# Moving pair products into feature order by ScalarE, VectorE and GpSimd in a DLRM tower on eight cores

## The chip, the cores and the metric

One Trainium2 chip, the same program on 8 cores, each with 256 of the 2048 samples and no traffic between cores. Times are device microseconds of the slowest core. Engines: PE (TensorE), ACT (ScalarE), DVE (VectorE), POOL (GpSimd), SP (queue for plain DMAs).

## The reference, cut to what matters

All in float32. `e` holds 26 gathered embedding rows of 64 per sample, `r_dense_t` 256 dense values.

```python
x = layer_norm(dense_t @ Wd.T, gd, bd)                       # (B, 128)
y = layer_norm(jnp.einsum('bnd,ed->bne', sparse_t, Ws), gs, bs)
y = jnp.einsum('bne,pn->bep', y, Wsi)                        # 26 features mixed to 32
y = jnp.swapaxes(layer_norm(y, gsi, bsi), 1, 2)              # (B, 32, 128)
T = jnp.concatenate([x[:, None, :], y], axis=1)              # (B, 33, 128)
Z = jnp.einsum('bnd,bmd->bnm', T, T)
Zflat = Z[:, TRIL_I, TRIL_J]                                 # 528 products of pairs
out = layer_norm(Zflat @ Wl.T, gl, bl)                       # 512, the first 384 are used
h = jnp.concatenate([z, r_dense_t], axis=1)
h = jnp.maximum(h @ W_top1 + b_top1, 0.0)                    # 512
h = jnp.maximum(h @ W_top2 + b_top2, 0.0)                    # 256
y = h @ W_top3
```

## The kernel before, in words

**Gathers.** GpSimd issues 52 indirect DMAs (L349), each of 128 table rows into `rows`; two streams of samples share a tile, so a tile needs two. From chunk 1 on each is followed by a memset of `spacer` (L356), which waits for the memset before it. Tiles are grouped in chunks 0 to 10, which signal one semaphore each: chunks 0 to 6 hold 2, 2, 3, 3, 3, 4 and 3 tiles, chunk 7 holds 3, chunks 8 to 10 one each. After the gathers GpSimd has nothing more to do.

**Units.** A core's 256 samples make 9 units, 16 samples per stream in units 0 to 6 and 8 in units 7 and 8. Per chunk: `transpose_rows` (L363, PE) to `p_rt`, `copy_rowsT` (ACT), `row_gram` (L373, PE) to `p_q`, `row_variance` (L1047, DVE), `row_rstd` (ACT), `scale_rows` (L1059, DVE). Per unit: `sum_features` (L383, PE), then for each stream h `copy_u` (ACT), `project` (L401, PE), `square` (ACT), `variance` (DVE), `unit_rstd` (ACT), `normalise` (L1074, DVE) into `tx`, `products` (L412, PE), `stage_products` (L785, ACT) into `zst`. `products` takes two samples at a time: 64 columns of weights, 68 moving columns (32 of each sample, and per sample the x column and a column of ones). Of the 4 quarter blocks of the result the two on the diagonal are wanted. Staging takes two ACT instructions.

**Blocks.** Units (0,1), (2,3), (4,5), (6), (7,8) make blocks 0 to 4 of 64, 64, 64, 32 and 32 samples. `merge` (L1085, DVE) folds the wanted half of the symmetric products into 16 slots by a predicated copy. `place_slots` (L426, PE) then multiplies with columns of the identity matrix, 16 matmuls per block (4 sample residues b, 4 groups j of partitions), to bring slot and partition into the layout that the weights `wl` want; a float32 matmul shows as two instructions. `copy_slots` (L1097, DVE) and `copy_last_slots` (L795, ACT) bring them from PSUM to `zs`. `interaction_out` (L449, PE) multiplies `zs` by `wl` in 5 steps m; `out_stats` (DVE), `join_var` (L465, PE), `out_rstd` and `norm_out` (ACT), `transpose_z` (L471, PE), `copy_zT` (ACT) or `scale_zT` (DVE) are the layer norm and the transpose.

**Top layers.** Two groups: blocks 0 and 1 (128 samples), blocks 2 to 4 (128 samples). `dense_part` computes the dense share of layer 1 early into `hpart`. `seed_first` (L496) and `seed_last` (L504) put it back into PSUM by a matmul with the identity, and `layer1` (L516, 4 quarters m) adds to it; then `relu1_*`, `layer2_*`, `relu2_*`, `layer3`, `copy_y`.

**What sets the order.** Each engine runs a list of calls written out by hand: PE from L593 to L739, ACT from L878 to L1035, DVE from L1161 to L1320. An engine takes its list in order and waits on counting semaphores, so a late instruction holds everything behind it on its engine. PSUM has 8 banks; `place_slots` and `interaction_out` of blocks 0 to 4 use `p_m`, `p_m`, `p_rt`, `p_q`, `p_u`, the last three once the chunks and units are through with them:

```python
out_bank = [p_m, p_m, p_rt, p_q, p_u]
```

## Time and profile before

| | |
|---|---|
| median of 3 runs | 124.19 us (124.02 to 124.39) |
| profiled execution, its own time | 123.77 us |
| span of its slowest core (2) | 121.9 us; cores 120.8 to 121.9 |
| busy: PE, PE weight load, DVE, ACT, POOL | 96.6, 66.3, 66.7, 57.6, 78.3 us |
| granted TensorE clock, mean by core | 0.972 to 0.986 |
| chain that ended last | POOL 57%, PE 23%, issue 9%, DMA 6%, DVE 2%, ACT 1% |

The time of an execution is a little longer than its span, which runs from the first to the last instruction. A busy digit is tenths of a slice. The chain is followed back from the last instruction, at each step to what released it.

### The profile page before, as it was taken

To read this page: it belongs to the slowest core of one execution; us is meant where nothing else is said; L and a number is where in the kernel's file an instruction comes from. 1 tells how busy PE (TensorE), PEld (TensorE's weight loads), DVE (VectorE), ACT (ScalarE), POOL (GpSimd) and SP (SyncE) were. 2 spreads that over 40 slices of the span, in tenths; PEclk is the share of its full clock that TensorE was granted. 3 is DMA by queue.
4 is the path that set the end of the run, shared out by engine and by line. 5 is a ranking of instruction groups with operands and counts; after the bars stand their busy time and mean duration, and the time that the engine had idled before them with its cause. 6 is when DMAs were issued, how large, how long until landed. Compare 5 with 4: busy or idle time off the path is not lost.

```text
span 121.9 us, 2461 instructions; the slowest of 8 cores (120.8 to 121.9 us)
## 1 busy us (share of the span) xinstructions
PE 96.6 (79%) x891; PEld 66.3 (54%) x891; DVE 66.7 (55%) x171; ACT 57.6 (47%) x171; POOL 78.3 (64%) x107
## 2 busy tenths in 40 slices
PE   0037167999746997988996699989799999998793
PEld 0026014353532875774545575657496785886792
DVE  0489795761851266166328808828539765564031
ACT  3100231116295865663627637279366667356302
POOL 4177889888889888889888898888890000000000
PEclk9999999999996579999999999999999999999999
DMA  2951291110860611110111011111010000000000
GB/s 68 183 167 22 85 359 46 22 22 11 249 231 18 198 26 22 22 20 18 22 22 20 13 27 22 22 22 26 12 22 11 8 0 0 8 0 5 0 0 0
DMA packets 2974, 6.22 MB, mean 51 GB/s; under 512 B 1233, under 2 KB 1490, under 8 KB 2706
## 3 DMA queue, kind: packets, MB, share of 16 engines
q1 hardware_dynamic: 866, 3.60, 8.9%
q0 software_dynamic: 1664, 1.71, 7.5%
q10 hardware_dynamic: 432, 0.76, 2.2%
q8 instruction: 7, 0.11, 0.4%
q14 instruction: 5, 0.04, 0.1%
HBM read 6.06 MB, written 0.00 MB: 50 GB/s over the span
## 4 chain that ended last, share of the span: by engine, by line
POOL 57%; PE 23%; issue 9%; DMA 6%; DVE 2%; ACT 1%; POOLq 0%
POOL rows L349 38%; POOL spacer L356 19%; DMA rows<-table_in,idx 3%; DMA ids_sb<-ids_in 3%; PE p_z L422 2%; PE p_rt L459 2%; PE p_u L395 2%; PE p_c L410 2%; PE p_m L532 1%; PE p_c L522 1%; PE p_m L522 1%; PE p_z L522 1%; PE p_rt L445 1%; PE p_q L459 1%; PE p_u L459 1%
## 5 line engine op out<-in xcount | busy, mean ns | idle before, releaser
L349 POOL DMA_INDIRECT rows<-table_in,idx x52 | 51.0, 980 | 12.7 <-issue 9.0
L356 POOL MEMSET spacer<- 128x512 f32 x48 | 26.1, 544 | 0.1
L410 PE MATMUL p_c<-usb,wcg 128*128 128x512 f32 (+1 forms) x36 | 19.1, 625 | 2.4 <-ACT usb L760 2.4
L1072 DVE TENSOR_REDUCE cvar<-csq 128x16 f32<-128x512 f32 (+1 forms) x18 | 11.2, 625 | 15.0 <-ACT csq L775 14.7
L395 PE MATMUL p_u<-mix,rows_n 128*128 128x192 f32 (+4 forms) x66 | 11.1, 309 | 4.0 <-DVE rows_n L1063 2.6
L760 ACT ACTIVATE usb<-p_u 64x512 f32<-64x512 f32 (+1 forms) x18 | 9.8, 544 | 8.2 <-PE p_u L395 7.9
L775 ACT ACTIVATE csq<-p_c 128x512 f32<-128x512 f32 (+1 forms) x18 | 9.8, 547 | 7.8 <-PE p_c L410 7.6
L395 PEld LDWEIGHTS p_u<-mix,rows_n 128*128 128x128 f32 x66 | 9.7, 190 | 6.7 <-DVE rows_n L1063 5.3
L1080 DVE TENSOR_TENSOR tx<-p_c,crstd 128x512 f32<-128x512 f32 (+1 forms) x18 | 11.2, 625 | 3.0 <-ACT crstd L783 1.7
L422 PEld LDWEIGHTS p_z<-tx 128*64 128x64 f32 x256 | 10.1, 142 | 3.1 <-issue 1.0
L422 PE MATMUL p_z<-tx 128*64 128x68 f32 x256 | 11.6, 233 | 0.0
L379 PEld LDWEIGHTS p_q<-gram,rowsT 128*128 128x128 f32 x52 | 8.1, 225 | 5.6 <-ACT rowsT L747 5.3
L379 PE MATMUL p_q<-gram,rowsT 128*128 128x128 f32 x52 | 9.9, 328 | 1.3 <-ACT rowsT L747 1.3
L410 PEld LDWEIGHTS p_c<-usb,wcg 128*128 128x128 f32 x36 | 6.0, 203 | 6.3 <-ACT usb L760 3.1
L1052 DVE TENSOR_TENSOR prod<-p_q,rows 128x384 f32<-128x384 f32 (+3 forms) x11 | 5.2, 471 | 6.8 <-PE p_q L379 6.6
L790 ACT ACTIVATE zst<-p_z 128x256 f32<-128x256 f32 (+1 forms) x18 | 6.4, 357 | 4.3 <-PE p_z L422 4.3
L753 ACT ACTIVATE rrstd<-rvar_e 128x6 f32<-128x6 f32 (+3 forms) x11 | 2.2, 204 | 12.3 <-DVE rvar_e L1057 10.4
L369 PEld LDWEIGHTS p_rt<-rows_pack,rows 128*128 128x128 f32 x26 | 3.6, 162 | 5.9 <-DMA rows<-table_in,idx 3.7
L369 PE MATMUL p_rt<-rows_pack,rows 128*128 128x128 f32 x26 | 5.8, 322 | 1.0 <-DMA rows<-table_in,idx 1.0
L595 PE MATMUL p_m<-rows_pack,wc 128*128 128x128 f32 x1 | 0.4, 448 | 7.6 <-DVE wc L1175 7.6
L1063 DVE TENSOR_TENSOR rows_n<-rows,rrstd 128x384 f32<-128x384 f32 (+3 forms) x11 | 5.2, 471 | 1.6 <-ACT rrstd L753 1.0
L588 PE MATMUL p_m<-wl,fold_w 128*64 128x512 f32 x10 | 6.0, 706 | 0.0
(162 smaller groups left out, 152.5 us busy)
## 6 DMA issues: line engine op xcount, KB each, us to landing
wl<-wl_in SPq DMA_DIRECT2D x1, 1280.0 KB
w<-w_in SPq DMA_DIRECT2D x1, 1280.0 KB
rows<-table_in,idx POOLq DMA_INDIRECT x52
w<-w_in SPq DMA_DIRECT2D x1, 512.0 KB
dense_pack<-dense_pack_in SPq DMA_DIRECT2D x1, 384.0 KB
rows_pack<-rows_pack_in ACTq DMA_DIRECT2D x1, 256.0 KB, 3.5
mix_pack<-mix_pack_in ACTq DMA_DIRECT2D x1, 247.0 KB
small_pack<-small_pack_in ACTq DMA_DIRECT2D x1, 238.5 KB
```

Of the source, the lines that this page charges most:

```text
L349: pool.indirect_dma_start(rows[:, t, h, :], None, A["table"], bass.IndirectOffsetOnAxis(ap=idx[:, n:n + 1], axis=0),).then_inc(s_landed[c] ...
L356: pool.memset(spacer[:], 0.0).then_inc(s_space, 1)
L369: last = pe.transpose(p_rt[:, n * P:(n + 1) * P], rows[:, lo + n, :, :].rearrange("p a d -> p (a d)"), ident)
L379: last = pe.matmul(p_q[:, n * P:(n + 1) * P], rowsT[:, n * P:(n + 1) * P], gram[:].rearrange("p a d -> p (a d)"), start=True, stop=True)
L395: last = pe.matmul(p_u[:, (a - FROM[k]) * PROJ:(b + 1 - FROM[k]) * PROJ], rows_n[:, t, :, :].rearrange("p a d -> p (a d)"), mix[:, t % PER ...
L410: pe.matmul(p_c[h][:, 0:w], wcg[:], usb[h][:, 0:w], start=True, stop=True).then_inc(s_c_in, 1)
L422: last = pe.matmul(p_z[h][half:half + 2 * PROJ, at:at + 2 * TW], pair[:, 0:2 * PROJ], pair, start=True, stop=True)
L760: act.activation(usb[h][0:D, 0:w], p_u[D * h:D * h + D, 0:w], ACT.Copy).then_inc(s_u, 1)
L775: act.activation(csq[h][:, 0:size], p_c[h][:, 0:size * PROJ].rearrange("p (a b) -> p a b", b=PROJ), ACT.Square, scale=float(PROJ) ** -0.5) ...
L790: act.activation(zst[:, lo:lo + size // GS, :, 0:PROJ], src[:, :, 0:2 * PROJ].rearrange("p g (a w) -> p g a w", a=2), ACT.Copy)
L1072: dve.tensor_reduce(cvar[h][:, 0:size], csq[h][:, 0:size], AX.X, ALU.add).then_inc(s_cvar, 1)
L1080: dve.tensor_tensor(tx[k % 2][:, half * h:half * h + half, 0:2 * PROJ].rearrange("p n (a w) -> p n a w", a=2), p_c[h][:, 0:size * PROJ].re ...
```

## The change

Blocks 0 to 2: `place_slots` is gone. `move_slots(n, b)` copies from `zst` to `zs` within SBUF, b = 0 and 1 on VectorE, b = 2 and 3 on ScalarE, 4 small copies each of 32 partitions (16x5 or 16x3 elements). Block 3: GpSimd does it for all four b, 16 copies after the gathers, each waiting for the one before it. Block 4 keeps `place_slots` and the two copies from PSUM. `interaction_out` waits for these, and for its bank (`bank_free`). Units 6 to 8 multiply single samples (32 columns of weights, 34 moving), twice as many matmuls, half as wide, in `tx_last`; they are staged by one instruction into `zst_last`, and `merge` of blocks 3 and 4 is half as wide. `seed_first` is gone: `layer1(0, m)` starts its own sum, and `relu1_first` adds `hpart` by a further VectorE instruction. The three lists have new orders.

```diff
+BY_DVE, BY_ACT, BY_POOL = (0, 1), (2, 3), (0, 1, 2, 3)
+PAIRED = 6
...
             pool.wait_ge(s_space, spaces)
+            first, size, _, _ = block_shape(3)
+            lo = (first - BLOCK_FROM[3]) // GS
+            pool.wait_ge(s_mrg, 4)
+            moved = 0
+            for b in BY_POOL:
+                src = zst_last[PROJ * b:PROJ * b + PROJ, lo:lo + size // GS, SLOTS:].rearrange("p g w -> p w g")
+                dst = zs[:, :, first:first + size].rearrange("p c (g b) -> p c b g", b=GS)
+                for j in range(4):
+                    w = min(PLACE, USED - PLACE * j)
+                    need(pool, s_moved, moved)
+                    moved += 1
+                    pool.tensor_copy(dst[PROJ * j:PROJ * j + PROJ, 0:w, b, :],
+                                     src[:, PLACE * j:PLACE * j + w, :]).then_inc(s_moved, 1)
...
+                    if k >= PAIRED:
+                        for a in (0, 1):
+                            sample = tx_last[k % 2][:, size * h + i + a, :]
+                            q, at = PROJ * (i % GS + a), i // GS * TW
+                            last = pe.matmul(p_z[h][q:q + PROJ, at:at + TW], sample[:, 0:PROJ], sample, start=True,
+                                             stop=True)
+                        continue
...
-                    pe.wait_ge(s_zs, n + 1)
-                    pe.wait_ge(s_zsv, n + 1)
+                    if n == 3:
+                        pe.wait_ge(s_moved, 4 * len(BY_POOL))
+                    else:
+                        pe.wait_ge(s_zs, min(n, 3) + 1)
+                        pe.wait_ge(s_zsv, min(n, 3) + 1)
+                    if n < 4:
+                        bank_free(n)
...
+            def move_slots(n, b):
+                first, size, _, _ = block_shape(n)
+                if b == BY_DVE[0]:
+                    dve.wait_ge(s_mrg, n + 1)
+                src = zst[PROJ * b:PROJ * b + PROJ, first // GS:(first + size) // GS, b % 2, SLOTS:].rearrange("p g w -> p w g")
+                dst = zs[:, :, first:first + size].rearrange("p c (g b) -> p c b g", b=GS)
+                for j in range(4):
+                    w = min(PLACE, USED - PLACE * j)
+                    last = dve.tensor_copy(dst[PROJ * j:PROJ * j + PROJ, 0:w, b, :], src[:, PLACE * j:PLACE * j + w, :])
+                if b == BY_DVE[-1]:
+                    last.then_inc(s_zsv, 1)
...
             def relu1_first():
+                size = group_samples(0)[1]
                 dve.wait_ge(s_h1_in[0], 1)
-                dve.tensor_scalar(h1[0][:].rearrange("p m s -> p (m s)"), p_m[:, 0:H1 // P * group_samples(0)[1]], 0.0,
-                                  None, ALU.max).then_inc(s_h1, 1)
+                link(dve.tensor_tensor(sum1[:].rearrange("p (m s) -> p m s", s=size),
+                                       p_m[:].rearrange("p (m s) -> p m s", s=size), hpart[:, :, 0:size], ALU.add))
+                dve.tensor_scalar(h1[0][:].rearrange("p m s -> p (m s)"), sum1[:], 0.0, None, ALU.max).then_inc(s_h1, 1)
```

ScalarE's `move_slots` is the same with `act.activation(..., ACT.Copy)` and signals `s_zs`. The new order of TensorE from transpose 8 on is:

```
transpose_rows(8), products(5, 1), row_gram(8), sum_features(6), layer1(0, 0), transpose_rows(9),
project(6, 0), row_gram(9), project(6, 1), transpose_rows(10), layer1(0, 1), interaction_out(2, 0),
sum_features(7), interaction_out(2, 1), row_gram(10), interaction_out(2, 2), project(7, 0),
products(6, 0), products(6, 1), project(7, 1), sum_features(8), interaction_out(2, 3), products(7, 0),
interaction_out(2, 4), project(8, 0), products(7, 1), project(8, 1), layer1(0, 2), join_var(2),
layer1(0, 3), products(8, 0), products(8, 1), interaction_out(3), place_slots(4), transpose_z(2),
join_var(3), interaction_out(4), seed_last(0), seed_last(1), transpose_z(3), join_var(4),
layer2_first(0), transpose_z(4), layer2_first(1), layer1(1, 0), layer1(1, 1), layer1(1, 2),
layer2_last(0, 0), layer1(1, 3), layer2_last(1, 0), layer2_last(0, 1), layer2_last(1, 1), layer3(0), layer3(1)
```

On VectorE `move_slots(0, 0)`, `(0, 1)` follow `merge(0)` behind unit 1, those of block 1 follow `merge(1)` and `scale_rows(5)`, and those of block 2 stand around `scale_rows(8)`; `merge(3)` stands ahead of `normalise(7, 0)`, `out_stats(2)` ahead of `variance(8, 0)`. On ScalarE the moves of block 0 stand among the steps of unit 2, those of block 1 around `copy_u(4, 0)`, those of block 2 between `copy_rowsT(9)` and `copy_rowsT(10)`, with `row_rstd(9)` and the squares of unit 6 behind them; `row_rstd(10)` follows `stage_products(6, 0)`.

## Rows read from the trace of the kernel before

**Rows 1.** The page, busy tenths in 40 slices, and the granted clock.
```profile
PE   0037167999746997988996699989799999998793
...
POOL 4177889888889888889888898888890000000000
PEclk9999999999996579999999999999999999999999
```

**Rows 2.** Chain that ended last: start us, us, what. Landing of chunk 8.
```profile
83.45 3.78 DMA rows<-table_in,idx
```

**Rows 3.** Timeline of core 2 (start us, us, engine, instruction [idle before]), 87 to 94.
```profile
87.27 0.14 PEld L369 LDWEIGHTS p_rt<-rows_pack,rows 128*128 128x128 f32 x1 [1.46 <-DMA rows<-table_in,idx]
...
90.07 0.95 POOL L349 DMA_INDIRECT rows<-table_in,idx  x1 [0.17 <-issue]
...
90.81 0.14 PEld L369 LDWEIGHTS p_rt<-rows_pack,rows 128*128 128x128 f32 x1
...
93.53 0.14 PEld L369 LDWEIGHTS p_rt<-rows_pack,rows 128*128 128x128 f32 x1
```

**Rows 4.** Timeline of core 0, its last gather and the transpose of chunk 10.
```profile
89.49 0.95 POOL L349 DMA_INDIRECT rows<-table_in,idx  x1 [0.17 <-issue]
...
92.13 0.15 PEld L369 LDWEIGHTS p_rt<-rows_pack,rows 128*128 128x128 f32 x1
```

**Rows 5.** Chain that ended last, TensorE from 95 to 111.
```profile
95.30 1.28 PE p_rt L445 x21
...
97.21 0.62 PE p_z L422 x16
...
98.96 0.67 PE p_m L522 x6
...
102.33 0.58 PE p_rt L459 x4
102.91 0.24 PE p_z L422 x8
103.15 0.43 PE p_rt L459 x4
103.58 0.71 PE p_q L445 x14
...
108.03 0.63 PE p_z L512 x2
...
108.78 1.23 PE p_u L459 x40
110.00 0.26 PE p_rt L476
110.26 0.20 PE p_rt L477
```

**Rows 6.** Timeline, the two ReLU instructions of VectorE.
```profile
108.34 0.68 DVE L1124 TENSOR_SCALAR h<-p_m 128x512 f32<-128x512 f32 x1
...
116.93 0.42 DVE L1129 TENSOR_SCALAR h<-p_z 128x256 f32<-128x256 f32 x1 [4.72 <-PE p_z L522]
```

**Rows 7.** Chain that ended last, two steps of the tail.
```profile
111.09 0.19 PE p_u L468 x2
...
117.34 0.89 PE p_m L532 x8
```

**Rows 8.** Groups of instructions by line and shape: xcount | busy, mean ns | idle.
```profile
L800 ACT ACTIVATE zs<-p_u 32x96 f32<-32x96 f32 x1 | 0.2, 243 | 0.5 <-PE p_u L445 0.5
...
L341 POOL MEMSET wcg<- 64x128 f32 x1 | 0.2, 199 | 0.0
```

**Rows 9.** Timeline, VectorE instructions beside a memset of GpSimd, and one alone.
```profile
11.77 0.30 DVE L1218 TENSOR_SCALAR selpb<-small_pack 128x160 f32<-128x160 f32 x1
11.87 0.66 POOL L356 MEMSET spacer<- 128x512 f32 x1
...
91.02 0.54 POOL L356 MEMSET spacer<- 128x512 f32 x1
...
91.09 0.49 DVE L1057 TENSOR_SCALAR rvar_e<-rvar 128x2 f32<-128x2 f32 x1
...
95.98 0.17 DVE L1057 TENSOR_SCALAR rvar_e<-rvar 128x2 f32<-128x2 f32 x1
```

More of the change, by code:

```diff
@@ L424, in products, with bank_free @@
                 last.then_inc(s_z_in, 1)
-            def place_slots(n):
-                first, size, _, _ = block_shape(n)
-                pe.wait_ge(s_mrg, n + 1)
+            def bank_free(n):
                 if n == 0:
@@ L521, in layer1 @@
                 for j in range(ZL):
[L522 to L523 removed]
+                    last = pe.matmul(h1_at(g, m), w1[:, j, m * P:(m + 1) * P], zT[g][:, j, :],
+                                     start=(g == 0 and j == 0), stop=(j == ZL - 1), skip_group_check=True)
                 if m == 3 or g == LAST and m == 1:
@@ L637, in _ @@
             row_gram(4)
-            place_slots(0)
+            products(2, 0)
             project(2, 1)
@@ L658, in _ @@
             sum_features(4)
-            place_slots(1)
             project(4, 0)
+            interaction_out(1, 0)
+            transpose_rows(6)
             project(4, 1)
-            transpose_rows(6)
-            interaction_out(1, 0)
             row_gram(6)
             interaction_out(1, 1)
+            interaction_out(1, 2)
             products(4, 0)
-            interaction_out(1, 2)
             interaction_out(1, 3)
+            sum_features(5)
             interaction_out(1, 4)
-            sum_features(5)
-            join_var(1)
             project(5, 0)
             project(5, 1)
-            transpose_z(1)
+            join_var(1)
             transpose_rows(7)
@@ L679, in _ @@
             products(5, 0)
-            seed_first()
+            transpose_z(1)
             transpose_rows(8)
             products(5, 1)
+            row_gram(8)
+            sum_features(6)
             layer1(0, 0)
-            sum_features(6)
-            row_gram(8)
-            layer1(0, 1)
             transpose_rows(9)
@@ L691, in _ @@
             project(6, 1)
-            layer1(0, 2)
             transpose_rows(10)
+            layer1(0, 1)
+            interaction_out(2, 0)
             sum_features(7)
+            interaction_out(2, 1)
             row_gram(10)
-            place_slots(2)
+            interaction_out(2, 2)
             project(7, 0)
             products(6, 0)
+            products(6, 1)
             project(7, 1)
             sum_features(8)
-            layer1(0, 3)
-            interaction_out(2, 0)
-            products(6, 1)
-            project(8, 0)
-            products(7, 0)
-            project(8, 1)
-            interaction_out(2, 1)
-            products(7, 1)
-            interaction_out(2, 2)
-            place_slots(3)
-            interaction_out(2, 3)
+            interaction_out(2, 3)
+            products(7, 0)
+            interaction_out(2, 4)
+            project(8, 0)
+            products(7, 1)
+            project(8, 1)
+            layer1(0, 2)
+            join_var(2)
+            layer1(0, 3)
             products(8, 0)
-            interaction_out(2, 4)
             products(8, 1)
             interaction_out(3)
-            join_var(2)
             place_slots(4)
-            seed_last(1)
+            transpose_z(2)
             join_var(3)
             interaction_out(4)
-            transpose_z(2)
             seed_last(0)
+            seed_last(1)
+            transpose_z(3)
             join_var(4)
-            transpose_z(3)
             layer2_first(0)
             transpose_z(4)
+            layer2_first(1)
             layer1(1, 0)
@@ L1087, in merge @@
                 first, size, _, _ = block_shape(n)
-                groups = zst[:, first // GS:(first + size) // GS, :, :].rearrange("p g a w -> p (g a) w")
+                if n < 3:
+                    groups = zst[:, first // GS:(first + size) // GS, :, :].rearrange("p g a w -> p (g a) w")
+                    width = 2 * size // GS
+                else:
+                    lo, width = (first - BLOCK_FROM[3]) // GS, size // GS
+                    groups = zst_last[:, lo:lo + width, :]
                 dve.wait_ge(s_zst, 2 * BLOCK_UNITS[n][1])
@@ L1287, in _ @@
             merge(2)
+            move_slots(2, 0)
             scale_rows(8)
+            move_slots(2, 1)
             row_variance(9)
+            scale_rows(9)
             variance(6, 0)
-            scale_rows(9)
             variance(6, 1)
             normalise(6, 0)
+            normalise(6, 1)
             row_variance(10)
-            normalise(6, 1)
+            variance(7, 0)
             scale_rows(10)
-            variance(7, 0)
-            copy_slots(2)
+            merge(3)
+            normalise(7, 0)
             variance(7, 1)
-            normalise(7, 0)
             normalise(7, 1)
-            merge(3)
+            out_stats(2)
             variance(8, 0)
```

213 lines of the change are left out of this document (121 added, 92 removed).

## The prediction, written before the changed kernel ran

> **What bounds the kernel now.** I read the slices of the span first (40 of 3.05 us, counted from 0) [rows 1]. GpSimd is busy at 0.8 to 0.9 until slice 29 and then idle; PE has holes until slice 28 and none in slices 29 to 35: two regimes. The chain that ended last, read second, is GpSimd work alone up to 83.45 and a gather's landing behind it [rows 2]. There are 52 gathers (0.95), each followed from chunk 1 on by a spacer memset (0.54) and a gap of 0.17, one per 1.66 us [rows 3, 9], so no other engine can hurry it. Then TensorE takes over. On this core the transpose of chunk 8 waited 1.46 us for its gather [rows 3], and on from there the transposes of chunks 9 and 10 started 3.54 and 6.26 us later with no wait; so TensorE was already the bound between 87.3 and 93.5, and it stays it to 110 us [rows 1]. Behind that comes the serial end of the last block. The span is 121.9, the profiled run 123.77, the median 124.19, so 0.42 above the run that I add to.
>
> So only three things can move the end: when the last gathers land, how much TensorE work stands between chunk 8 and the end of block 4's interaction product (110.0), and the tail behind it. What leaves TensorE before 87.3 (two placings of a 64 block, 1.28 each [rows 5], and the seed) makes it wait longer for a gather: nothing.
>
> **Term 1, TensorE between chunk 8 and chunk 10.** The two orders hold the same work there but for two quarters of layer 1, (0,1) and (0,2), which now come later: 2x0.67 [rows 5], so that TensorE alone could reach transpose 10 after 4.9 instead of 6.26 us. (Gram 8 only changes places. The slot moves of block 2 stand on ScalarE ahead of its copy for gram 10, not of the copies that these steps need.) Then the landing decides. The last gather was issued at 90.07 here [rows 3]. Core 2's wait shows 3.82 us from a gather's start (83.45) to its use at 87.27 [rows 2, 3]; core 0 used its last rows 2.64 us after their gather [rows 4]. I take 2.9, nearer to core 0 because there it is the last gather too: chunk 10 is usable at 92.97, 0.56 earlier than 93.53. Bounds: 0, and 0.82 with 2.64. **-0.6**.
>
> **Term 2, TensorE from transpose 10 to the end of interaction_out(4).** Before: 93.53 to 110.00, 16.47 us. Unit prices [rows 5]: placing 1.28 (64 block) and 0.71 (32), one step of interaction_out(2) 0.58 behind full-width work (0.43 behind column tiles, so a change costs 0.15), quarter of layer 1 0.67, the product of a 32 block 1.23. Gone: placings 2 and 3, 1.99, and the first seed_last half ahead of block 4's product, 0.63 [rows 5]. Come in: layer1(0,1) and (0,2), which stood ahead of transpose 10, 1.34; transpose_z(2) stands ahead of the product instead of behind it, 0.46 (the two rows at 110). Single samples: a half of unit 6 is now 32 instructions of 34 columns on 32-wide tiles; the like is a placing of a 32 block, 32 instructions of 40 and 24 columns at 0.71 with a change of tiling, 0.56 without. Products of units 6 to 8 cost 0.62 for a half of 16 samples behind full width (0.47 without the change) and 0.24 for a half of 8 (0.39 with it), 0.62+0.47+0.39+3x0.24=2.20, and will cost 0.71+0.56+3x0.43+0.28=2.84: +0.64. These make -1.99-0.63+1.34+0.46+0.64=-0.18. In the new order all five steps of interaction_out(2) stand behind full-width work instead of three: 2x0.15=+0.30. Together **+0.1** (bounds -0.3, if narrow products cost no more than paired ones, and +0.6).
>
> I followed the dependences in this order too, with row durations. tx(6,1) is ready at about 97.8 and needed at 98.8; scale_rows(10), which now stands behind normalise(6,1) and merge work, at 99.7 and needed at 100.0; tx(8,0) at 105.05 and needed at 105.4. Margins of 0.3 us, but no hole. The sum of layer 1 adds a second 128x512 DVE instruction (0.68 [rows 6]) ahead of out_stats(4); it ends at 110.0, and the product at 110.2: hidden, by 0.2. Staging single samples is one ScalarE instruction in place of two, merges of blocks 3 and 4 halve: both off the path, since place_slots(4) waits behind interaction_out(3).
>
> **Term 3, the tail.** Now the chain is: product end 110.00, join_var(4) at 111.09, then rstd, z, transpose, zT, layer 1 of the last group [rows 5, 7]. New: both halves of seed_last (1.26) and transpose_z(3) 0.26 stand ahead of join_var(4), which starts 1.52 instead of 1.09 behind the product; layer2_first(0) then holds transpose_z(4) another 0.1: +0.53. Against it layer2_first(1), 0.89 at 117.34 [rows 7], moves into the wait; the half of ReLU that the next step needs ended at 117.35 [rows 6], so 0.85 of it is won. **-0.3** (bounds -0.85 and +0.5).
>
> **Term 4, slots moved by ScalarE and VectorE.** In each of blocks 0 to 2: on ScalarE 8 instructions of 32x80 or 32x48, at about 0.23 (a 32x96 copy took 0.243 [rows 8]), 1.8 us in place of one copy; on VectorE 8 copies, about 0.2 each (between the 0.17 of a 128x2 and the 0.30 of a 128x160 tensor_scalar [rows 9]), 1.6 in place of one. Blocks 0 and 1 end long before the gathers do, which covers both. The surprise is on VectorE. Its small SBUF-to-SBUF tensor_scalar rvar_e takes 0.17 us alone, but 0.49 when it starts in a memset of GpSimd, ending 0.02 behind it [rows 9]. And the other way: the one memset that met a running 128x160 tensor_scalar took 0.66 instead of 0.54. So a copy waits for GpSimd's instruction, and GpSimd for a copy. I expect the 8 copies of a block to stretch from 1.6 to about 5 us (two or three per 1.66 us period); in blocks 0 and 1 that is a delay which the gather-bound stage swallows, if it leaves 1.5 to 4 us before 87.3: TensorE's waits there and the two freed placings, 2.6 us, cover it. For the gathers: some 18 copies fall before 91.6; half fall in gaps, 9 delay GpSimd by about 0.045 (a third of the 0.12 of 160 elements, there are 80 or 48): **+0.4**. Bounds: 0, and 18x0.12=2.2.
>
> The Trainium skill's page "SBUF — State Buffer", section "Who interferes with whom", has this as a lock: a VectorE copy in two-port mode and a GpSimd instruction exclude each other for the whole instruction. By this rule the copies, which "VectorE: DVE Perf Modes" (Mode 2×_2P) would let into that mode, speak against the change; taken at full length, 18 copies of 0.2 would cost 3.6 us at worst, beyond my sum. The trace agrees that there is exclusion [rows 9].
>
> **Term 5, block 3 by GpSimd.** 16 copies, each waiting for the one before. merge(3) ends at about 100.0 (staging of unit 6 at 99.7), interaction_out(3) starts at 106.1: 6.1 us, 0.38 for each. No row has a GpSimd copy. Below: a 64x128 memset took 0.20, and no gap; above: a 128x512 memset 0.54 plus the gap of 0.17 behind it [rows 3, 9], 0.71. Nearest in size is the small memset [rows 8], with the same gap 0.37, just in time: **0**. Behind that wait stand place_slots(4), joins, everything: a late copy is paid in full.
>
> **Sum:** -0.6+0.1-0.3+0.4+0 = -0.4: 123.4 against 123.77, and 123.8 against the median.
>
> **Rivals.** A measurement can tell about 0.3%, 0.37 us.
> (A) *Balance*, as summed: 123.3 to 124.4. 0.36.
> (B) *The released TensorE work is won*: chunk 10 lands early (-0.8), GpSimd is not held (0), narrow products are cheap (-0.3), tail -0.3, sum -1.4: 122.8. For it: core 0's 2.64 us, and DVE copies that only use gaps. 0.26.
> (C) *The other side: the 16 GpSimd copies come late.* Decides at 0.38 us each. At 0.5 they take 8.0, 1.9 over the 6.1, +1.5 in all: 125.7. For it: a copy reads as well as writes, and the small memset with the gap leaves nothing. Against: the 32x40 pieces are small. 0.17.
> (D) *The VectorE copies hold the gathers*: 2.2 instead of 0.4, so +1.4, 125.6. For it: rows 9. Against: GpSimd gets the turn at the end of its own gather, as rvar_e which starts there ends only with the memset. 0.14.
> (E) *The clock*: PE at 0.7 and 0.4 in slices 10 and 11 was followed by a granted clock of 0.6, 0.5, 0.7, that is partly the lower level, 1.2 GHz [rows 1]. The hole that I expect before transpose 10 is 0.4 us, so I give 0.04; price: half speed for some 3 of the 16 us, 2.5 us on the sum, 126.3.
> The rest, 0.03, lies near no change. As a check on the words of the change: block 3's and 4's slots really leave or keep TensorE as said, but most of the 2 us freed after transpose 10 is filled by layer 1, so that the change may well "do nothing".
>
> **The numbers.** A gives 0.17 to faster and 0.19 to same; B all to faster; C, D, E to slower. The time is A's. The range reaches from B's with some room to C, D and E's lower part, leaving out 2 in 10.
>
> **What would show it.** Transpose 10 at 93.0 to 93.5 and PE without holes behind it; rvar-like stretched VectorE copies, ending with GpSimd's instructions, in blocks 0 and 1; last gather issued 0.4 later; interaction_out(3) not waiting for s_moved; join_var(4) 1.5 behind the product, the second layer without the 0.89. Wrong if PE waits for GpSimd, if the last gather starts over 1 us later, or if the clock falls.

## The result, and the profile after

| | before | changed |
|---|---|---|
| median of 5 executions | 124.02 us (123.55 to 124.39) | 124.32 us (122.34 to 125.40) |
| ratio changed / before | | 0.9893, 95% [0.9852, 0.9935] |
| profiled execution, its span | 123.77, 121.9 us | 122.50, 120.5 us |
| median span of one core (40 and, in a later set, 48 spans changed; 88 before) | 121.2 us | 119.75, 120.15 us |

The ratio compares fast executions only and so leaves out three of the changed kernel's five (124.32, 125.18, 125.40), in which some cores fell behind at a lower clock; over all five the two medians hardly differ, and why that happens so much more often to the changed kernel is part of the answer below. So there are two results. The median span of a core is 1.05 to 1.45 us shorter. The metric, which is the slowest of 8 cores, gains that in some executions (122.3) and loses as much in others (125.4). The forecast was 123.8 in a range of 122.5 to 126.2.

The page of the changed kernel, the slices of its slowest core (1), as in [rows 1]:

```profile
PE   0037158999857869799949379989989699999993
...
POOL 4278889888988888988889888889883006600000
PEclk9999999999999999999999955999999999999999
```

GpSimd again sets the pace until slice 29. TensorE now has a notch in slice 31 (0.6) where [rows 1] had none, and holes in slices 20 and 22 (0.4 and 0.3), behind which the granted clock is 0.5 in slices 23 and 24; the 6 6 of GpSimd in slices 33 and 34 are the copies of block 3. The chain that ended last, on the same core (start us, us, what), from ScalarE's copy of chunk 10's rows to the end:

```profile
94.11 0.29 ACT rowsT L770
...
94.54 0.65 PE p_rt L494 x4
...
98.31 0.70 PE p_z L444 x59
...
100.88 0.26 PE p_z L444 x16
...
105.30 1.15 PE p_q L494 x40
...
107.84 1.23 PE p_u L494 x40
109.07 0.63 PE p_c L539 x2
...
110.22 0.14 PE p_u L503 x2
110.36 1.00 PE p_m L560 x8
...
118.59 0.27 ACT y L886
```

Three marks cut the end of the kernel into pieces: the transpose of chunk 10, the end of block 4's interaction product, and the end of `y`. Before they stand at 93.53, 110.00 and 120.40 [rows 3, 5] (the last is `y`, 0.27 from 120.13). After they stand at 92.46 (in the timeline below), 109.07 (107.84 + 1.23) and 118.86. The differences of the pieces are -1.07, +0.14 (16.61 against 16.47) and -0.61 (9.79 against 10.40): -1.54 in all. The sum had -0.6 and +0.4, then +0.1, then -0.3 in them.

**Up to transpose 10.** The timeline of core 1 (start us, us, engine, instruction [idle before]), the last gathers and what stands beside them:

```profile
88.93 1.22 DVE L1151 COPY_PREDICATED zst<-lower,zst 128x512 f32<-128x512 uint32 x1
...
89.57 1.36 POOL L355 DMA_INDIRECT rows<-table_in,idx  x1 [0.17 <-issue]
...
91.36 2.73 ACT L835 ACTIVATE zs<-zst 32x80 f32<-32x80 f32 x8
...
92.36 0.97 DVE L1164 COPY zs<-zst 32x80 f32<-32x80 f32 x4
92.46 0.14 PEld L388 LDWEIGHTS p_rt<-rows_pack,rows 128*128 128x128 f32 x1 [0.55 <-DMA rows<-table_in,idx]
...
94.54 0.65 PE L494 MATMUL p_rt<-wl,zs 128*64 128x256 f32 x4 [1.02 <-ACT rowsT L770]
```

From the last gather's start to its use are 2.89 us, against a forecast of 2.9. That it fits so well is luck: cores 1 to 3 have it at 2.86 to 2.89 because their last gather takes 1.35 instead of 0.95, the other five have 2.42 to 2.57. Over all 8 cores the use comes at 91.86 on average instead of 92.93, -1.07. Of this, 0.51 is a shorter way from gather to use (2.64 instead of 3.15: TensorE is through with its other work and waits), and 0.56 is that the last gather itself starts earlier, 89.22 instead of 89.78. Term 4 had it starting later. Why it doesn't, the timeline of the kernel before shows on core 4:

```profile
54.22 0.54 DVE L1063 TENSOR_TENSOR rows_n<-rows,rrstd 128x384 f32<-128x384 f32 x1
54.30 1.29 POOL L349 DMA_INDIRECT rows<-table_in,idx  x1 [0.17 <-issue]
```

A gather that starts within a VectorE instruction with two SBUF inputs lasts 1.29 instead of 0.95. Each core of the kernel before has one or two lengthened gathers between 46 and 58 us (1.18 to 1.64), all beside `scale_rows` or `merge`; on cores 0 to 3 (1.48 to 1.64) the copy of slots from PSUM ran beside them too, and which of the two did it the rows don't tell. In this execution of the changed kernel there is none between 20 and 87 us: about 0.5 us per core. It is not the order alone. Experiment 5 keeps the new order and brings the copy from PSUM back, and its cores 0 to 3 have the lengthened gather at 54 to 55 us again (1.48 to 1.59).

**The copies.** VectorE's 8 of block 1, on core 1, beside the gathers:

```profile
46.43 3.29 DVE L1164 COPY zs<-zst 32x80 f32<-32x80 f32 x8
46.51 0.97 POOL L355 DMA_INDIRECT rows<-table_in,idx  x1 [0.17 <-issue]
```

Four copies with GpSimd at rest take 0.97 (the row at 92.36), 0.24 each, so 8 would take 1.9; beside gathers they take 3.29, while the gathers stay at 0.97 and, the next, 0.95. VectorE is held, as [rows 9] showed, but here it alone pays. The groups of that core by line and shape (xcount | busy us, mean ns | idle):

```profile
L1164 DVE COPY zs<-zst 32x80 f32<-32x80 f32 x18 | 6.6, 365 | 0.3
...
L835 ACT ACTIVATE zs<-zst 32x80 f32<-32x80 f32 x18 | 6.2, 347 | 0.7 <-DVE zst L1151 0.4
...
L377 POOL COPY zs<-zst_last 32x40 f32<-32x40 f32 x12 | 3.0, 248 | 9.1 <-DVE zst_last L1151 8.4
```

GpSimd's 16 copies took 4.78 us from 99.89, 0.30 each, and were through 0.48 ahead of the first matmul of interaction_out(3) (105.15). ScalarE's took 0.347, where I had 0.23.

**The new wait.** In the timeline above the transpose of chunk 10 and a quarter of layer 1 (0.83) follow each other, then TensorE waits 1.02 us, until 94.54: ScalarE does 8 copies in 2.73 us and only then copies chunk 10's rows out of `p_rt`, the bank that interaction_out(2) writes to. In [rows 1] there is no such hole.

### The profile page after: what moved, and what is told of

It reads as the page before. It is cut to its first block, busy times and chain, and to the rows that moved or that the text cites. A ratio compares the mean times of both kernels' runs of the same rounds, so it can differ in the third digit from the quotient of the medians.

```text
span 120.5 us, 2377 instructions; the slowest of 8 cores (119.4 to 120.5 us)
## 1 busy us (share of the span) xinstructions
PE 93.0 (77%) x825; PEld 61.1 (51%) x825; DVE 76.3 (63%) x194; ACT 63.1 (52%) x185; POOL 82.4 (68%) x123
## 3 DMA queue, kind: packets, MB, share of 16 engines
q0 software_dynamic: 1664, 1.71, 7.3%
## 4 chain that ended last, share of the span: by engine, by line
POOL 40%; PE 36%; issue 9%; DMA 5%; ACT 4%; DVE 3%; POOLq 0%
POOL rows L355 27%; POOL spacer L362 13%; PE p_c L429 7%; PE p_u L414 4%; PE p_q L398 3%; DMA ids_sb<-ids_in 3%; PE p_m L494 3%; PE p_rt L494 2%; PE p_z L448 2%; DMA rows<-table_in,idx 2%; ACT zs L835 2%; PE p_rt L388 2%; PE p_z L444 1%; PE p_c L550 1%; PE p_m L550 1%
## 5 line engine op out<-in xcount | busy, mean ns | idle before, releaser
L414 PE MATMUL p_u<-mix,rows_n 128*128 128x192 f32 (+4 forms) x66 | 11.9, 323 | 3.9 <-DVE rows_n L1110 3.5
L414 PEld LDWEIGHTS p_u<-mix,rows_n 128*128 128x128 f32 x66 | 10.2, 198 | 7.5 <-DVE rows_n L1110 6.2
L1133 DVE TENSOR_TENSOR tx<-p_c,crstd 128x512 f32<-128x512 f32 x12 | 8.1, 687 | 5.4 <-ACT crstd L809 3.4
L377 POOL COPY zs<-zst_last 32x40 f32<-32x40 f32 (+1 forms) x16 | 3.9, 241 | 9.4 <-DVE zst_last L1151 8.4
L1164 DVE COPY zs<-zst 32x80 f32<-32x80 f32 (+1 forms) x24 | 9.1, 380 | 0.4
L448 PE MATMUL p_z<-tx 128*64 128x68 f32 x192 | 8.2, 228 | 1.2 <-ACT zst L823 0.8
L835 ACT ACTIVATE zs<-zst 32x80 f32<-32x80 f32 (+1 forms) x24 | 8.0, 332 | 0.7 <-DVE zst L1151 0.4
L448 PEld LDWEIGHTS p_z<-tx 128*64 128x64 f32 x192 | 6.8, 136 | 2.9 <-issue 1.4
L809 ACT ACTIVATE crstd<-cvar,epscol 128x16 f32<-128x16 f32 (+1 forms) x18 | 5.5, 303 | 4.1 <-DVE cvar L1119 2.8
```

The costliest lines, as they stand in the source:

```text
L414: last = pe.matmul(p_u[:, (a - FROM[k]) * PROJ:(b + 1 - FROM[k]) * PROJ], rows_n[:, t, :, :].rearrange("p a d -> p (a d)"), mix[:, t % PER ...
L448: last = pe.matmul(p_z[h][half:half + 2 * PROJ, at:at + 2 * TW], pair[:, 0:2 * PROJ], pair, start=True, stop=True)
L835: last = act.activation(dst[PROJ * j:PROJ * j + PROJ, 0:w, b, :], src[:, PLACE * j:PLACE * j + w, :], ACT.Copy)
L1164: last = dve.tensor_copy(dst[PROJ * j:PROJ * j + PROJ, 0:w, b, :], src[:, PLACE * j:PLACE * j + w, :])
```

## The experiments

All are timed against the kernel before on the same chip. Spans of cores are given where the ratio alone would hide which cores carry it. The first four ran together, then four, then four.

**1. Only the single samples**, added to the kernel before: is the product with 34 columns dearer or cheaper than the paired one?

```diff
+PAIRED = 6
...
+                    if k >= PAIRED:
+                        for a in (0, 1):
+                            sample = tx_last[k % 2][:, size * h + i + a, :]
+                            q, at = PROJ * (i % GS + a), i // GS * TW
+                            last = pe.matmul(p_z[h][q:q + PROJ, at:at + TW], sample[:, 0:PROJ], sample, start=True,
+                                             stop=True)
+                        continue
```

> The kernel before with one part of the change alone: units 6 to 8 multiply single samples, staged by one instruction, merges of blocks 3 and 4 half as wide; orders and placings as before. Theory now (rows of the changed kernel: the six products take 0.70 for two, 0.26, 0.26, 0.49 for two, 1.71 in all, against 2.20 before): 0.5 us off TensorE's packed stretch, so 0.3 to 0.6 us faster than before, ratio about 0.996. Rival, the recorded term (2.84 us): 0.6 us slower, ratio 1.005. A third: the products sit beside waits and nothing changes, 1.000.

Ratio 0.9978 [0.9950, 1.0006]. The chain that ended last, of its slowest core:

```profile
97.61 0.39 PE p_z L428 x32
...
100.37 0.39 PE p_z L428 x32
...
101.39 0.26 PE p_z L428 x16
```

32 narrow instructions take 0.39 where 16 paired ones took 0.62 [rows 5]; with four of 0.26 the six halves cost 1.82. Term 2 had 2.20 for before and 2.84 for after. The interval excludes +0.64 us (0.5%), and goes as well with the 0.4 that the rows show as with nothing.

**2. Only the new tail**, in the kernel before.

```diff
             place_slots(4)
-            seed_last(1)
+            transpose_z(2)
             join_var(3)
             interaction_out(4)
-            transpose_z(2)
             seed_last(0)
-            join_var(4)
+            seed_last(1)
             transpose_z(3)
+            join_var(4)
             layer2_first(0)
             transpose_z(4)
+            layer2_first(1)
```

> The kernel before with the new order of the end alone: transpose_z(2) ahead of and both halves of seed_last behind block 4's product, layer2_first(1) in the wait for the last zT, norm_out(2) and relu2_first earlier. Theory now: the product ends 0.2 us earlier (0.63 out, 0.46 in) and from its end to the last instruction 9.8 instead of 10.4 us: 0.6 to 0.8 us faster, ratio 0.994. Rival, the recorded term: join_var(4) is held by the seeds, 0.3 us faster, 0.9975, or if the seeds cost in full and layer2_first(1) was hidden before, 0.5 slower, 1.004.

Ratio 0.9983 [0.9958, 1.0008]. Its chain that ended last, core 3:

```profile
109.52 1.23 PE p_u L459 x40
...
120.27 0.27 ACT y L841
```

From the product's end (110.75) to that of `y` are 9.79 us, to the hundredth what the changed kernel has, and 0.61 less than before: the tail acts by itself and stands in the trace as a gain. The median span of a core is 120.6 against 121.0. The time shows 0.2 +- 0.3 us of it, so the 0.6 to 0.8 that I expected did not arrive there.

**3. Every GpSimd copy of block 3 twice**, to the same place: the price of rival C.

```diff
+                    pool.tensor_copy(dst[PROJ * j:PROJ * j + PROJ, 0:w, b, :],
+                                     src[:, PLACE * j:PLACE * j + w, :]).then_inc(s_moved, 1)
+                    pool.wait_ge(s_moved, moved)
+                    moved += 1
...
-                        pe.wait_ge(s_moved, 4 * len(BY_POOL))
+                        pe.wait_ge(s_moved, 8 * len(BY_POOL))
```

> The changed kernel with every one of GpSimd's 16 copies of block 3 made twice (the output stays the same). Theory: the copies took 4.78 us and ended 0.5 us ahead of interaction_out(3); 32 take 9.6, so the product waits for about 4.3 us and the whole is 4.0 to 4.4 us slower than the changed kernel (ratio to before about 1.024). Rival: something else (place_slots(4), the layer norm of block 3) has slack to hide part of it and under 3 us come through.

Ratio 1.0479 [1.0445, 1.0514]. The timeline of core 3:

```profile
108.64 2.36 PE L498 MATMUL p_q<-wl,zs 128*32 128x128 f32 x40 [4.25 <-POOL zs L381]
```

Its windows (us, PE busy (x) PEld DVE ACT POOL, granted clock, DMA share, GB/s):

```profile
104.00:108.00 4.00, 0.39 (x32) 0.27 (x23) 0.40 (x3) 0.89 (x4) 3.20 (x14) 1.00 0.00 0
108.00:112.00 4.00, 3.36 (x74) 2.90 (x74) 0.85 (x6) 0.24 (x1) 0.46 (x3) 0.57 0.01 4
```

The wait is 4.25: 16 more copies of 0.30 are 4.8, less the 0.48 to spare, 4.3. But the median span of a core is 125.9, 6.15 above the changed kernel's 119.75. While TensorE waited (0.39 us busy of 4) its clock was taken back: 0.57 in the next 4 us, mostly the lower level of 1.2 GHz, and the product, 1.15 us in the changed kernel's chain, took 2.36. I had expected 4.0 to 4.4 us. A hole of 4 us on TensorE costs more than 4 us.

**4. ScalarE's copies of block 2 given to GpSimd**, ahead of its copies for block 3.

```diff
+            first, size, _, _ = block_shape(2)
+            pool.wait_ge(s_mrg, 3)
+            for b in BY_ACT:
...
+                    pool.tensor_copy(dst[PROJ * j:PROJ * j + PROJ, 0:w, b, :],
+                                     src[:, PLACE * j:PLACE * j + w, :]).then_inc(s_moved, 1)
...
-            move_slots(2, 2)
-            move_slots(2, 3)
```

> The changed kernel with the half of block 2's slots that ScalarE moves (2.7 us of ScalarE, ahead of its copy for gram 10) given to GpSimd, which is idle from 91.5 to 99.9 us. Theory: interaction_out(2, 0) waited 1.02 us for ScalarE; with 8 GpSimd copies (0.30 each, 91.5 to 93.9) it can start at about 94.0 instead of 94.5, and rowsT(10) is ready 1.3 us earlier, so 0.4 to 1.0 us faster than the changed kernel (ratio to before 0.981 to 0.986). Rival: that wait is covered by a later one (the chain of unit 8, or GpSimd's copies of block 3, which had 0.5 us left), so nothing changes, 0.989; or GpSimd's copies hold VectorE's copies of the same block and the product starts later: slower.

Ratio 1.0227 [1.0169, 1.0286], where I had expected a gain. The timeline of core 7:

```profile
93.70 0.14 PEld L399 LDWEIGHTS p_rt<-rows_pack,rows 128*128 128x128 f32 x1 [3.06 <-DMA rows<-table_in,idx]
93.99 2.88 POOL L376 COPY zs<-zst 32x80 f32<-32x80 f32 x8 [2.13 <-DMA rows<-table_in,idx]
...
96.92 0.69 PE L508 MATMUL p_rt<-wl,zs 128*64 128x256 f32 x2 [1.58 <-POOL zs L376]
```

The copies start only when the last gather has landed (GpSimd waited 2.13 for it), and TensorE waits for them 1.58 more. Cores 0 and 2 of this execution, with a mean granted clock of 0.986 and 0.972, end at 121.2 and 121.3, 1.5 above the 119.75; TensorE waits 2.23 us there, where the changed kernel waits 0.8 to 1.0, so most of the 1.5 is this wait. The other six, at 0.930 to 0.959, end at 122.6 to 124.5. On five of them the clock falls to 0.50, or nearly, for 3 to 6 us behind the wait; core 4 lost it earlier, in 60 to 76 us (0.65 and 0.50). Of its 48 spans 37 have a mean below 0.965.

**5. and 6. Blocks 0 and 1, then block 2, placed by TensorE again**, the rest as changed.

```diff
+PLACED = (0, 1, 4)
...
+            place_slots(0)
...
-            move_slots(0, 0)
-            move_slots(0, 1)
+            copy_slots(0)
```

```diff
+PLACED = (2, 4)
...
-            interaction_out(2, 0)
+            place_slots(2)
...
-            move_slots(2, 0)
+            copy_slots(2)
```

> The changed kernel with the slots of blocks 0 and 1 placed by TensorE and copied from PSUM again, as before; block 2, 3, 4 as changed. Theory: in that stretch the gathers set the pace, so taking 2.6 us off TensorE there won nothing; what it did is leave PE at 0.53 busy in 60 to 68 us and bring the granted clock to 0.5 to 0.6 in 68 to 76 us. With the placings back the clock stays at 1.0 there and the time is that of the changed kernel or up to 0.5 us less (ratio to before 0.985 to 0.990), with a mean clock up from 0.971. Rival: the moved slots were what gained, so this kernel gives back 0.5 us or more (0.994 and up).

> The changed kernel with block 2's slots placed by TensorE and copied from PSUM again (its steps of the product behind gram 10). Theory: it puts 1.28 us back on TensorE, but closes the hole of 1.0 us that waited for ScalarE's copies, so within 0.5 us of the changed kernel (ratio to before 0.987 to 0.994). Rival: each microsecond of TensorE behind transpose 10 comes through in full, 1.3 us slower than the changed kernel (1.000).

Ratios 0.9958 [0.9929, 0.9987] and 0.9905 [0.9859, 0.9952]; median spans of a core 120.0 and 119.85, of before on that chip 121.1. Experiment 5's ratio lies where I had put the rival, that the moved slots were what gained. But the changed kernel timed again has 0.9951 (experiment 11), and neither of the two differs from it by more than the intervals. So no gain of moving the slots to other engines is to be seen in the time. In experiment 6 the placing (1.28), back on TensorE, fills the hole of 0.8 to 1.0 that the copies had left. In experiment 5 the last gather starts at 89.82 on average, as before (89.78), and the clock in 68 to 76 us is 0.79 to 1.00 instead of the changed kernel's 0.57 to 0.79; I had expected 1.00. Of its 96 spans 13 have a mean below 0.965, 7 of them in two executions of 128 and 137.5 us.

**7. and 8. The hole ahead of interaction_out(2)**: a second quarter of layer 1 into it, or another order of the steps of block 2 around it.

```diff
             layer1(0, 1)
+            layer1(0, 2)
             interaction_out(2, 0)
```

```diff
-            interaction_out(2, 0)
             sum_features(7)
-            interaction_out(2, 1)
             row_gram(10)
+            interaction_out(2, 0)
+            interaction_out(2, 1)
             interaction_out(2, 2)
```

In the second one copy group on ScalarE and one on VectorE also move behind the copy of chunk 10's rows and the merge work.

> The changed kernel with layer1(0, 2), 0.67 us, moved from behind project(8, 1) into the hole ahead of interaction_out(2, 0). Theory: the hole of 1.02 us takes it, but behind project(8, 1) the chain of unit 8 (tx ready 0.3 us before its products) is then the bound: 0.1 to 0.4 us faster than the changed kernel (ratio 0.986 to 0.989). Rival: TensorE alone is the bound behind the hole, 0.67 us faster (0.984).

> The changed kernel with block 2's moves around the chunk steps in another order: ScalarE copies rowsT(10) and does row_rstd(9) between its two groups of moves, VectorE does row_variance(9) and scale_rows(9) ahead of its second group, TensorE does sum_features(7) and gram 10 ahead of all steps of interaction_out(2). Theory: sum_features(7) starts at 93.8 instead of 95.1 and no engine waits for the moves; project(7, 0) starts 0.6 to 1.2 us earlier and the end comes 0.5 to 0.8 us earlier than in the changed kernel (ratio 0.983 to 0.985). Rival: the squares and the rstd of unit 6, now 0.3 us later, take the place of the wait, and nothing changes (0.989).

Ratios 0.9976 [0.9944, 1.0009] and 0.9933 [0.9890, 0.9975]; median spans 120.1 and 119.9. Both missed what I expected (0.986 to 0.989, 0.983 to 0.985). The hole can be filled, but it comes back: on core 4 of experiment 7 it is 0.33 instead of 0.84, and project(7, 0) starts at 96.88 instead of 96.66. The timeline of core 4 in experiment 8:

```profile
91.70 0.33 PE L388 MATMUL p_rt<-rows_pack,rows 128*128 128x128 f32 x1
...
92.60 1.36 ACT L835 ACTIVATE zs<-zst 32x80 f32<-32x80 f32 x4
...
94.14 1.52 PE L494 MATMUL p_rt<-wl,zs 128*64 128x256 f32 x12
...
96.63 0.67 PE L429 MATMUL p_c<-usb,wcg 128*128 128x256 f32 x2 [0.97 <-ACT usb L783]
```

In the changed kernel the same core transposes chunk 10 at 91.75 and starts project(7, 0) at 96.66; here these are 91.70 and 96.63. The steps of interaction_out(2) stand where the hole was, and TensorE waits 0.97 for `copy_u` instead. From 92.60 to 96.63 ScalarE has hardly a gap (busy 4.28 of the 5.0 us from 91.7 to 96.7): its queue looks to be the bound of this stretch, and then TensorE's order can't help. That was not tested by taking work off ScalarE.

**9. and 10. Fillers for the clock**: 3 and 4 matmuls of 240 columns, whose result nothing reads, ahead of transpose_rows(5) and sum_features(4); in 10 with the orders of 7 and 8 as well.

```diff
+            def fill():
+                pe.matmul(p_z[0][:, 272:512], ident, denseT[:, 0, 0:240], start=True, stop=True, skip_group_check=True)
...
+            pe.wait_ge(s_zst, 5)
+            for _ in range(3):
+                fill()
...
+            pe.wait_ge(s_zst, 7)
+            for _ in range(4):
+                fill()
```

> The changed kernel with 3 and 4 matmuls of 240 columns that nobody reads, put on TensorE ahead of transpose_rows(5) and sum_features(4), where it waited 1.7 and 1.9 us for a gather and for VectorE. Theory: holes there (PE 0.53 busy in 60 to 68 us) bring the granted clock to 0.5 to 0.6 in 68 to 76 us, on some cores for longer, and such a core ends 2 to 3 us later than the others; with the holes filled the clock stays at 1.0, fewer than 1 in 10 cores lie under a mean clock of 0.965 (1 in 5 in the changed kernel, about none in the kernel before), and the median of all executions falls below that of the changed kernel by 0.5 us or more. Rival: the clock falls whatever TensorE does there; then the fillers cost 0 to 1 us.

> The fillers, the order of block 2 as in the experiment e8_block2_order, and layer1(0, 2) in the hole of 0.97 us that was left there ahead of project(7, 0). Theory: the end comes 0.5 to 1 us earlier than in the changed kernel on most cores, without the cores of low clock: ratio to before 0.980 to 0.988, and all executions under that of the kernel before. Rival: the chain of unit 8 bounds the rest, and it is as fast as e8_block2_order on its best cores, 0.990.

Ratios 0.9888 [0.9836, 0.9940] and 1.0019 [0.9974, 1.0064], the second far from the 0.980 to 0.988 that I expected; median spans 119.75 and 120.5. The windows of core 5 in experiment 9, its slowest (123.6 us), and columns as above:

```profile
60.00:68.00 8.00, 8.00 (x72) 5.94 (x68) 5.69 (x14) 4.53 (x17) 7.17 (x11) 1.00 0.13 21
68.00:76.00 8.00, 6.58 (x43) 3.92 (x43) 5.44 (x13) 6.06 (x16) 7.17 (x10) 1.00 0.13 23
92.00:95.00 3.00, 1.32 (x9) 1.10 (x11) 1.70 (x7) 1.98 (x8) 0.14 (x1) 0.90 0.06 11
95.00:98.00 3.00, 3.00 (x13) 1.94 (x12) 1.88 (x3) 1.21 (x5) 0.00 (x0) 0.50 0.01 3
98.00:101.00 3.00, 3.00 (x12) 1.30 (x8) 1.44 (x4) 0.58 (x2) 0.00 (x0) 0.50 0.00 0
```

In the changed kernel core 1 has TensorE busy 4.26 of 8 us in 60 to 68, and the granted clock is 0.57 from 68 to 76. With the fillers it is busy throughout, and the clock is 1.00 behind it, on all eight cores; one of 48 spans has a mean below 0.965. So far the expectation was right. The time isn't better for it: the median of the executions is 124.30, of the changed kernel beside it 123.95 (experiment 11). The median span stayed at 119.75, as on a typical core that stretch is set by the gathers, which hide a TensorE at the lower clock. And the same core shows a second place. From 92 to 95 TensorE is 1.32 us busy of 3 (it waited 2.76 for the last rows), and from 95 to 101, where it is the bound, its clock is 0.50, 1.2 GHz. At half speed those six microseconds hold three of work. Core 0, with a wait of 2.86, lost its clock in the same way (0.50 and 0.53) and ended at 122.4. Four cores with waits of 2.14 to 2.74 kept it and ended at 119.6 to 120.3; core 3, with 2.14:

```profile
95.00:98.00 3.00, 3.00 (x79) 1.71 (x77) 2.35 (x7) 1.58 (x6) 0.00 (x0) 1.00 0.01 3
```

**11. The changed kernel once more**, beside 9, 10 and 12.

> The changed kernel once more, unaltered but for a blank line, beside the others: the share of cores under a mean clock of 0.965 should again be near 1 in 5 and the ratio 0.985 to 0.993.

Ratio 0.9951 [0.9899, 1.0002], a little above the expected 0.985 to 0.993; medians 123.95 and 124.12. Its slowest core (4, 123.5 us), timeline:

```profile
88.09 0.92 DVE L1151 COPY_PREDICATED zst<-lower,zst 128x512 f32<-128x512 uint32 x1
...
88.42 1.35 POOL L355 DMA_INDIRECT rows<-table_in,idx  x1 [0.17 <-issue]
...
90.48 0.97 POOL L355 DMA_INDIRECT rows<-table_in,idx  x1 [0.17 <-issue]
...
93.61 0.14 PEld L388 LDWEIGHTS p_rt<-rows_pack,rows 128*128 128x128 f32 x1 [2.85 <-DMA rows<-table_in,idx]
```

and its windows:

```profile
92.00:95.00 3.00, 1.39 (x9) 1.10 (x11) 1.56 (x8) 1.91 (x7) 0.00 (x0) 0.90 0.07 11
95.00:98.00 3.00, 3.00 (x14) 1.87 (x10) 1.88 (x3) 1.31 (x4) 0.00 (x0) 0.50 0.01 3
98.00:101.00 3.00, 3.00 (x12) 1.30 (x8) 1.44 (x4) 0.40 (x2) 0.00 (x0) 0.50 0.00 0
```

The last but one gather starts within merge(2), whose copy with two SBUF inputs started first, and takes 1.35 instead of 0.95; the last rows are used 2.85 us after TensorE was free, and the clock goes to 0.50 for 6 us. In the first trace of the changed kernel it was the last gather that met merge(2) on cores 1 to 3 (rows at 88.93 and 89.57 above); they waited 0.52 to 0.55 and kept their clock. On core 5 there the other order can be seen:

```profile
87.41 0.95 POOL L355 DMA_INDIRECT rows<-table_in,idx  x1 [0.17 <-issue]
87.75 1.33 DVE L1151 COPY_PREDICATED zst<-lower,zst 128x512 f32<-128x512 uint32 x1
...
89.06 0.95 POOL L355 DMA_INDIRECT rows<-table_in,idx  x1 [0.17 <-issue]
...
91.57 0.14 PEld L388 LDWEIGHTS p_rt<-rows_pack,rows 128*128 128x128 f32 x1 [0.74 <-DMA rows<-table_in,idx]
```

Here the gather started first, kept its 0.95, and the VectorE copy took 1.33. Whoever starts first goes through, the other one is lengthened. The Trainium skill's page "SBUF — State Buffer", section "Who interferes with whom", has it so ("Issue order, not op shape, decides who blocks"), and the rows of these two cores agree. What is added is a little less than the time for which the two overlap: 0.40 of 0.59 us for the gather, 0.5 of 0.61 for the copy, which takes 0.82 alone.

These two cores also show what the hole is made of. TensorE is free at about 90.8 us on both. But the last gather starts 1.42 us later (90.48, 89.06), and its rows are used 3.13 us behind that instead of 2.51. Of the 1.42, the collision is 0.40; an earlier lengthened gather (46.51, 1.29 us) is 0.34, and the first gather of all started 0.79 later. Why the way to the use is 0.6 longer the rows don't tell. So the collision is a part of the hole and not the whole of it, though the two go together: in the profiled executions of the changed kernel, of this repetition and of experiment 9, the seven cores whose last but one gather was lengthened waited 2.1 to 2.9 us, the other 17 at most 0.8.

How often: in the changed kernel's two sets 8 of 40 and 14 of 48 spans have a mean granted clock below 0.965, with a median span of 121.4 and 121.8 us, against 119.6 and 119.9 for the rest. Of the kernel before's 88 spans in the set of 9 to 12 none has. With 8 cores, only two of the 11 executions have none such.

These need not be cores like core 4, though. Core 1 of the same execution (mean 0.958, 122.2 us) loses its clock while the gathers still run:

```profile
60.00:68.00 8.00, 5.90 (x50) 4.43 (x48) 4.01 (x9) 2.72 (x11) 7.34 (x10) 0.79 0.10 19
68.00:76.00 8.00, 5.46 (x14) 3.11 (x14) 4.92 (x14) 5.81 (x17) 7.17 (x11) 0.61 0.11 21
```

From 88 us on it has 1.00, but it starts the transpose of chunk 10 at 93.94, without a wait for the rows, where the changed kernel's cores start it at 91.6 to 92.5. Core 2 (0.944, 121.7 us; 0.72 and 0.50 in these windows) is alike, and so is the slowest core of experiment 7 (0.931, 123.1 us; 0.64 and 0.50). So there are two places where the clock is lost, and on these cores the gathers hide the loss of the first only while it is short: 0.57 over 8 us is hidden, that of cores 1 and 2 is not. Experiment 9 closed the first place and left the second.

**12. A shorter spacer**, 448 columns instead of 512.

```diff
-                            pool.memset(spacer[:], 0.0).then_inc(s_space, 1)
+                            pool.memset(spacer[:, 0:448], 0.0).then_inc(s_space, 1)
```

> The changed kernel with GpSimd's spacer memset over 448 instead of 512 columns, about 0.06 us less for each of 48: the gathers end 2.6 us earlier. Theory: transposes 8 to 10 of the changed kernel start when their gathers land or little later, so the end moves with them until TensorE alone is the bound: 1.0 to 2.2 us faster than the changed kernel (ratio 0.972 to 0.981). Rival: TensorE and the chain over VectorE were already the bound in 70 to 92 us, so it gains under 0.5 us (0.985 and up).

Ratio 0.9830 [0.9789, 0.9870], medians 122.91 and 124.12, median span 119.0: the fastest of all kernels here, ahead of the changed one run beside it (123.95). The pitch of a gather falls from 1.66 to 1.60 us, and 48 of them are 2.4 us earlier, of which a core keeps 1.15: the gathers still set the pace, and behind them other work does. The gain is a little smaller than I expected (0.972 to 0.981). The clock falls in it too (13 of 48 spans, 5 of them in one execution of 126.48), which the slowest of 8 pays again.

## Why the prediction was right or wrong

The range held the result, and the median of 124.32 lies 0.5 above the forecast. Three of the recorded signs of being right missed all the same (transpose 10 at 92.46 instead of 93.0 to 93.5, a hole behind it, the last gather earlier instead of later), and one of the signs of being wrong came: the clock fell. By the ratio, 124.02 x 0.9893 = 122.7, the case that came about is B (122.8), to which I gave 0.26, and not A. The reason isn't B's, though.

**Term 1** (-0.6). The size was about right: on average it gave -0.51. The landing that it rests on, 2.9 us, was met on core 1 by luck, as its last gather was lengthened; the average is 2.64, the other value that I had.

**Term 4** (+0.4) failed in its sign. The step "9 delay GpSimd by about 0.045" is refuted: gathers beside one-source copies take 0.95 to 0.97. It also looked at the wrong instructions: in these rows it is those of VectorE with two SBUF inputs that lengthen a gather, and I didn't ask where the new order would put them. The last gather starts 0.56 earlier, an error of 1 us. That these copies would lock GpSimd out at full length (3.6 us) is refuted by the same rows. That copies in blocks 0 and 1 stretch and are hidden was right (3.29 instead of 1.9 us; "about 5" was too much).

**Term 2** (+0.1) gave the right sum, 0.14, by two errors. The narrow products: +0.64 forecast, but the changed kernel's chain has 0.70 + 0.26 + 0.26 + 0.49 = 1.71 us (two halves stand in one row in the first and in the last) against 2.20 before, -0.49. I had taken a placing of 40 and 24 columns with its change of tiling as the like, and experiment 1 shows 0.39 for 32 narrow instructions, 12 ns each. The other is the step "Margins of 0.3 us, but no hole": I followed what VectorE makes for TensorE, and left ScalarE's queue out, in which 8 copies stand ahead of copy_rowsT(10). 8 x 0.347 instead of 8 x 0.23 makes it 0.9 us later, nearly the whole wait of 1.02 us. The two errors cancel by luck.

**Term 3** (-0.3). The way went as forecast: join_var(4) 1.15 behind the product instead of 1.52, layer2_first(1) in the wait. It measures -0.61 in the trace, and experiment 2 gives the same 9.79 us. Mis-sized was the delay of join_var(4): the two halves of the seed took 0.63 and 0.43 instead of 1.26.

**Term 5** (0) was right, at 0.30 per copy against a limit of 0.38, and experiment 3 shows its price where it fails, rival C, with the clock's share that I had not put in.

**Rival E** (0.04) was priced well (half speed, 2.5 us) and given far too small a chance. Two steps failed. The first is "What leaves TensorE before 87.3 ... makes it wait longer for a gather: nothing": the longer waits cost the clock in 60 to 84 us, and on some cores more than the gathers hide (cores 1 and 2 of experiment 11 end 2.05 and 1.55 us behind the median span of 120.15). The second is that I asked only whether the hole of the forecast (0.4 us) would cost the clock on a typical core. The hole differs by core, from none to 2.9 us, and the slowest of 8 decides. The windows of experiments 9 and 11 show that loss on the slowest core of each. Which of the two places made the two longest executions of the first set (125.18 and 125.40) the rows don't tell; and whether the time would fall if both were closed was not tried.

What stays open: how much of a core's gain each part gives in the time itself (-0.27 and -0.2 us in experiments 1 and 2 are within their intervals of nothing), why a hole of 2.78 us keeps the clock on a core of experiment 6 and one of 2.76 loses it on a core of experiment 9, and why experiment 10 is slower than 9 (in its profiled execution 7 of 8 cores have the last but one gather lengthened, against 6). A version with the shorter spacer and merge(2) moved out of the last gathers' way was not run.

## What to carry to other kernels

Freeing an engine that then waits for something else is not free of risk: drained ahead of its critical stretch, TensorE waited 0.5 us in the good case and, with a wait of 2.9 on one core, ran at half its clock for 6 us. A hole in a stretch that another engine bounds is not free either, if the clock that it costs is still low when TensorE is needed. When a program's time is that of its slowest core, look at the spread of a wait over the cores, not at its mean. And when work moves to another engine's queue, go through every instruction that now stands behind it there: here the hole came from ScalarE, which looked to be off the path.

## What the runs showed of the hardware that I had not expected

- Small copies within SBUF: 32x80 float32 took 0.347 us on ScalarE (a 32x96 copy from PSUM 0.243 [rows 8]), 0.24 on VectorE with GpSimd at rest and 0.365 on average; 32x40 took 0.248 on GpSimd, 0.30 from start to start with a wait for the one before.
- A gather's issue took 0.95 to 0.97 beside VectorE's one-source copies of 32x80, and 1.29 to 1.36 in the rows shown (up to 1.51 in experiment 9) when it started within a `scale_rows` of three tiles or a `merge`, which have two SBUF inputs. When the gather started first it kept 0.95, and the copy of `merge` took 1.33.
- The granted clock falls core by core: in one execution of experiment 4 two cores kept 0.97 and more and six did not. In one of experiment 9 waits of 2.14 to 2.74 us on four cores left it at 1.00, and waits of 2.76 and 2.86 on two others were followed by 0.50 for about 6 us.
